# A transformer on one core: PSUM banks handed out by estimated time, two-bank scores, outputs transposed back in row tiles

## The chip, the cores and the metric

One core of one Trainium2 chip runs the whole program in one launch. The metric is the device time in microseconds, the median of several runs. TensorE multiplies matrices into PSUM (8 banks of 128 partitions by 512 float32 here); VectorE, ScalarE and GpSimd take the results out and compute between; SyncE starts the DMAs.

## The reference

Four transformer layers act on x of 8 sequences of 128 tokens by 128 features, in float32. Each layer has self attention, cross attention to a context of 128 tokens by 96 features, and an MLP of width 512, each with a normalization modulated by a condition, and a residual. All attentions have 16 heads.

```python
def attend(q, k, v):                        # 16 heads of 8 (layers 0, 3) or of 64 (layers 1, 2)
    p = softmax(einsum('bhnd,bhmd->bhnm', q, k) * HD ** -0.5)
    return einsum('bhnm,bhmd->bhnd', p, v)
for layer in range(4):
    x = x + attend(*qkv(modulate(ln(x)))) @ Wo           # layer 1 rotates q and k (rope)
    x = x + attend(q(modulate(ln(x))), *kv(ctx)) @ Wo    # layer 1 too
    h = modulate(ln(x))
    x = x + (gelu(h @ W1 + b1) @ W2 + b2)                # layer 2: (h @ Wa + ba) * gelu(h @ Wg + bg)
```

## The kernel before

The 8 sequences go as 4 pairs; a pair's attention is cut into 4 quads of 4 heads, and each quad has one slot, so there are 128 slots: 32 narrow (heads of 8), 32 wide with rope, 32 wide without ("plain"), 32 narrow. In slot n TensorE applies the probabilities of quad n-2, makes the scores of quad n, transposes the shifted scores of quad n-1, projects the queries and keys of quad n+2 and, for wide quads, transposes the outputs of quad n-2 back; the normalizations, value and output projections and the MLPs are put at the end of chosen slots. VectorE takes the row maximum of the scores and subtracts it, ScalarE takes the exponents and copies projections out of PSUM, GpSimd rotates the queries and keys of the rope layer. Four PSUM banks hold the scores, and the other four are a ring that all other products pass through in a fixed round. Every engine runs its own list in order, and TensorE waits, before it writes a bank, until the reader of what was there is done.

Of the kernel before, what the change touches and what calls it, by code (L numbers as in the profile page):

```python
# [30 lines left out]
GELU = [ACT.Gelu, ACT.Gelu, ACT.Gelu, ACT.Gelu_apprx_tanh]  # L31

# [56 lines left out]
START, END = -3, SLOTS + 7  # L89
# [11 lines left out]
def up_slot(i):  # L101
    return attention_out_slot(i - PAIRS) + 3


def norm_slot(i):
    return up_slot(i) - 1 if is_mlp(i) else FIRST[i] - lead(i) - 1


def out_slot(i):
    return up_slot(i) + 1 if is_mlp(i) else attention_out_slot(i)  # L110


def up_group(i):

    return 1 if GLU[layer_of(i)] else 2
# [26 lines left out]
def up_at(n):  # L142
    return [i for i in MLP_ITEMS if up_slot(i) == n]


def down_at(n):
    return [i for i in MLP_ITEMS if out_slot(i) == n]
# [6 lines left out]
OUT_ORDER = [i for n in range(START, END) for i in outs_at(n) + down_at(n)]  # L154
# [14 lines left out]
SCORE, RING_AT, RING = 0, 4, 4  # L169


def ring_places():


    at, there, places = 0, [None] * RING, {}

    def place(key, banks=1):
        nonlocal at
        if at + banks > RING:
            at = 0  # L180
# [6 lines left out]
    for n in range(START, END):  # L187
        if n - 2 in WIDE_NO:
# [12 lines left out]
        if n in CTX_NORM_AT:  # L201
            place(("ctx_norm", CTX_NORM_AT[n]))
            place(("ctx_proj", CTX_NORM_AT[n]))
        for i in norms_at(n):
            place(("norm", i))
        for m in wide_qk_at(n):
            place(("qk", m, 0))
            place(("qk", m, 1))
        for i in narrow_qk_at(n):
            place(("qk8", i))  # L210
        if n - 2 in WIDE_NO:
            place(("back", n - 2))
# [6 lines left out]
        for i in outs_at(n) + down_at(n):  # L219
            place(("out", i))  # L220
        for i in up_at(n):
            for u in range(F // up_group(i)):
                place(("up", i, u))
    return places
# [33 lines left out]
def build(nc, x, ctx, small, mod_weights, weights, out):  # L258
# [3 lines left out]
    with ExitStack() as stack:  # L262
# [82 lines left out]
        def ring(key):  # L345
            return ps[:, RING_AT + PLACE[key][0], :]
# [65 lines left out]
        up_projected = sem("up_projected")  # L412
        gate_ready = sem("gate_ready")
# [6 lines left out]
        def taken(key):  # L420

            kind, i = key[0], key[1]
            if kind == "mod":
                return mod_taken, i + 1
            if kind == "heads":
                return o64_ready, WIDE_NO[i] + 1
# [6 lines left out]
            if kind == "back":  # L433
                return oT_ready, WIDE_NO[i] + 1
            if kind == "out":
                return x_ready, OUT_NO[i] + 1
            if kind == "up":
                if i in GLU_MLP:
                    return glu_ready, F * GLU_MLP[i] + key[2] + 1
                return hidden_ready, F * PLAIN_MLP[i] + up_group(i) * (key[2] + 1)  # L440
# [61 lines left out]
        def _(pool):  # L502
# [89 lines left out]
            for n in range(START, END):  # L592
                for m in wide_qk_at(n):
                    if m in ROPE_NO:
                        rotate(m)
                for i in narrow_qk_at(n):
                    mask_k(i)
                if n == START + 1:
                    pool.wait_ge(rest_loaded, 16)
                    add_bias(0)  # L600
                for i in range(1, PAIRS):
                    if norm_slot(i) == n + 3:
                        normalize(i)
# [3 lines left out]
                for i in outs_at(n) + down_at(n):  # L607
                    if i + PAIRS < ITEMS:
                        normalize(i + PAIRS)
                        add_bias(i + PAIRS)  # L610

        @block.scalar
        def _(act):
# [32 lines left out]
            def take_back(n):  # L646
                i, q = QUAD[n]
                e = ATT_ITEM[i]
                act.wait_ge(back_turned, WIDE_NO[n] + 1)
                if q == 0:  # L650
                    wait_oT(e)
                nc.scalar.copy(oT[e % 2][:, 2 * q:2 * q + 2, :], ring(("back", n)).rearrange("p (g c) -> p g c", g=2)  # L652
                               ).then_inc(oT_ready, 1)

            def gelu(i):
                e, layer = MLP_ITEM[i], layer_of(i)
                for f in range(F):

                    act.wait_ge(up_projected, F * e + (f // up_group(i) + 1) * up_group(i))
# [5 lines left out]
                    g = up_group(i)  # L665
                    if GLU[layer]:
                        nc.scalar.activation(gate[e % 2][:, f, :], ring(("up", i, f))[:, W:2 * W], GELU[layer],
                                             bias=bias).then_inc(gate_ready, 1)
                    else:
                        nc.scalar.activation(hidden[e % 2][:, f, :], ring(("up", i, f // g))[:, f % g * W:(f % g + 1) * W], GELU[layer],  # L670
                                             bias=bias).then_inc(hidden_ready, 1)

# [61 lines left out]
            for n in range(START, END):  # L734
# [22 lines left out]
                for i in up_at(n):  # L757
                    gelu(i)

        @block.vector  # L760
        def _(dve):
# [46 lines left out]
            def score_blocks():  # L808
                return ps[:, SCORE:SCORE + 4, 0:W].rearrange("p h (b m) -> p h b m", b=NB)

            def take_top(n):
                k = QUAD_NO[n]
                dve.wait_ge(scores_ready, k + 1)
                nc.vector.tensor_reduce(top[k % 2][:].rearrange("p (h b) -> p h b", b=NB), score_blocks(), AX.X,  # L814
                                        ALU.max).then_inc(top_ready, 1)

            def shift(n):
                k = QUAD_NO[n]
                dve.wait_ge(top_ready, k + 1)
                if k >= 2:  # L820

                    dve.wait_ge(turned_ready, k - 1)
                nc.vector.tensor_tensor(shifted[k % 2][:].rearrange("p (h b) m -> p h b m", b=NB), score_blocks(),  # L823
                                        top[k % 2][:].rearrange("p (h b) -> p h b", b=NB).unsqueeze(3)
                                        .to_broadcast([P, 4, NB, P]), ALU.subtract).then_inc(shifted_ready, 1)

            def divide(n):
                k, at = WIDE_NO[n], RING_AT + PLACE["heads", n][0]
                o = ps[:, at:at + 2, 0:4 * (HALF + 1)].rearrange("p b (h d) -> p b h d", d=HALF + 1)
# [45 lines left out]
            def glu(i):  # L875
                e, k, layer = MLP_ITEM[i], GLU_MLP[i], layer_of(i)
                for f in range(F):
                    dve.wait_ge(gate_ready, F * k + f + 1)
                    at = layer * 2 * F + f
                    nc.vector.scalar_tensor_tensor(out=hidden[e % 2][:, f, :], in0=ring(("up", i, f))[:, 0:W],  # L880
# [16 lines left out]
            for n in range(START, END):  # L897
# [18 lines left out]
                for i in outs_at(n) + down_at(n):  # L916
# [3 lines left out]
                for i in up_at(n):  # L920
                    if i in GLU_MLP:
                        glu(i)

        @block.tensor
        def _(pe):
# [18 lines left out]
            def scores(n):  # L944
                k, (i, q) = QUAD_NO[n], QUAD[n]
                if k:

                    pe.wait_ge(shifted_ready, k)
                if is_narrow(i):
# [28 lines left out]
            def apply_probs(n):  # L978
                k, (i, q) = QUAD_NO[n], QUAD[n]
                e, at = WIDE_ITEM[i], RING_AT + PLACE["heads", n][0]  # L980
# [3 lines left out]
                for b in range(NB):  # L984
                    for h in range(4):
                        for half in range(2):
                            rows = slice(HALF * half, HALF * half + HALF)
                            last = mm(ps[rows, at + b, h * (HALF + 1):(h + 1) * (HALF + 1)], probsT[k % 2][:, NB * h + b, rows],  # L988
# [35 lines left out]
            def mlp_up(i):  # L1024
                s, p = divmod(i, PAIRS)
                layer = layer_of(i)
                pe.wait_ge(weights_loaded[s], 16)
                pe.wait_ge(hT_ready, NORMT_NO[i] + 1)
                g = up_group(i)
                for f in range(F):  # L1030
                    if f % g == 0:
                        dst = await_place(("up", i, f // g))
                    for j in range(2 if GLU[layer] else 1):

                        at = j if GLU[layer] else f % g
# [111 lines left out]
            def project_out(i):  # L1147
# [5 lines left out]
                else:  # L1153
                    pe.wait_ge(oT_ready, WIDE_NO[FIRST[i] + QUADS - 1] + 1)
# [10 lines left out]
            for n in range(START, END):  # L1165
# [33 lines left out]
                for i in down_at(n):  # L1199
                    mlp_down(i)  # L1200
                for i in up_at(n):
                    mlp_up(i)
# [136 lines left out]
```

## Time and profile before

| what | value |
| --- | --- |
| time, median of 3 runs | 799.8 us (798.21 to 802.27) |
| the profiled execution's own time, its span | 798.32 us, 796.5 us |
| TensorE matmuls busy | 722.5 us, 91% of the span |
| VectorE, ScalarE, GpSimd busy | 505.5, 420.5, 342.4 us |
| the chain that ended last | TensorE 76%, VectorE 10%, ScalarE 5%, issue 4%, GpSimd 3% |
| granted TensorE clock | 0.998 of full speed |

The chain is followed back from the last instruction, each time to what released it or to the instruction before it on its engine, so its shares say on which engine the path to the end lies. Busy times count an engine's instructions without overlap between them; a matmul's own duration (its mean) is longer than its share of the busy time where neighbours overlap.

### The profile page before, as it was taken

What the parts mean: (1) busy time and instruction counts of PE and PEld (TensorE: products, weight loads), DVE (VectorE), ACT (ScalarE), POOL (GpSimd) and SP (SyncE); (2) the same over time, 40 slices, a digit from 0 to 9 for tenths busy, and PEclk for the clock granted to TensorE, in tenths of its full rate; (3) what the DMA queues carried; (4) which work ended last, traced back from release to release, by engine and by line L of the source; (5) the groups of instructions that cost most, each with busy time, mean ns of one, the idle gap of its engine ahead of it and who ended that gap; (6) DMA issues with size and microseconds to landing.
All of it is one profiled execution on the core that took longest, in us unless ns stands there. A gap on an engine that the chain in (4) does not pass through costs nothing.

```text
span 796.5 us, 23985 instructions
## 1 busy us (share of the span) xinstructions
PE 722.5 (91%) x10024; PEld 590.4 (74%) x10024; DVE 505.5 (63%) x884; ACT 420.5 (53%) x828; POOL 342.4 (43%) x565
## 2 busy tenths in 40 slices
PE   5998988899989899899999999999999989888875
PEld 4776666687778778787878888888888877666664
DVE  4699887675765765656535445546445568889761
ACT  2455666556444444546465454445456457455663
POOL 5245335988877877856502201101102314523311
PEclk9999999999999999999999999999999999999999
DMA  8320000000000020000002000000000000000000
GB/s 323 150 105 5 3 2 2 2 2 2 2 1 3 2 107 2 2 2 2 3 9 99 2 2 2 2 2 2 2 2 1 2 2 2 2 2 2 9 8 14
DMA packets 5673, 17.70 MB, mean 22 GB/s; under 512 B 1472, under 2 KB 3776, under 8 KB 4800
## 3 DMA queue, kind: packets, MB, share of 16 engines
q1 hardware_dynamic: 5568, 16.18, 5.5%
q8 instruction: 81, 1.33, 0.7%
q14 instruction: 24, 0.20, 0.1%
HBM read 15.65 MB, written 0.52 MB: 20 GB/s over the span
## 4 chain that ended last, share of the span: by engine, by line
PE 76%; DVE 10%; ACT 5%; issue 4%; POOL 3%; DMA 0%; ACTq 0%; POOLq 0%; DVEq 0%
PE ps L988 9%; PE ps L1157 8%; PE ps L1100 8%; PE ps L1012 7%; PE ps L1136 7%; PE ps L1101 7%; PE ps L956 5%; PE ps L1036 5%; DVE top L814 4%; PE ps L974 4%; DVE shifted L823 4%; PE ps L965 4%; PE ps L1049 3%; PE ps L1000 2%; PE ps L1120 2%
## 5 line engine op out<-in xcount | busy, mean ns | idle before, releaser
L631 ACT ACTIVATE probsT<-ps 128x512 f32<-128x512 f32 x256 | 139.0, 594 | 270.2 <-PE ps L1012 270.1
L814 DVE TENSOR_REDUCE top<-ps 128x8 f32<-128x1024 f32 x128 | 156.6, 1224 | 45.0 <-PE ps L956 26.7
L823 DVE TENSOR_TENSOR shifted<-ps,top 128x1024 f32<-128x1024 f32 x128 | 156.7, 1224 | 4.4
L517 POOL TENSOR_TENSOR var_eps<-mean_var,epsilon 128x2 f32<-128x2 f32 x48 | 9.5, 199 | 268.8 <-DVE mean_var L773 268.8
L572 POOL TENSOR_TENSOR qk<-unrotated,small_sb 128x512 f32<-128x512 f32 x64 | 80.5, 1279 | 45.4 <-ACT unrotated L704 45.3
L988 PEld LDWEIGHTS ps<-v,probsT 128*64 128x64 f32 x2048 | 65.9, 137 | 38.1 <-DVE by_cos L860 16.0
L988 PE MATMUL ps<-v,probsT 128*64 128x65 f32 x2048 | 73.8, 224 | 20.1 <-DVE by_cos L860 10.1
L1012 PE MATMUL ps<-small_sb,shifted 64*128 64x64 f32 x2048 | 90.2, 228 | 0.6
L888 DVE TENSOR_TENSOR xs<-ps,xs 128x256 f32<-128x256 f32 x48 | 20.4, 424 | 104.7 <-PE ps L1157 86.6
L1012 PEld LDWEIGHTS ps<-small_sb,shifted 64*128 64x128 f32 x2048 | 76.1, 140 | 12.7 <-issue 1.6
L587 POOL TENSOR_SCALAR unrotated<-k,small_sb,zero 128x256 f32<-128x256 f32 x64 | 34.8, 561 | 107.9 <-ACT k L721 107.9
L1100 PE MATMUL ps<-hT,wide_w 128*128 128x256 f32 x256 | 80.4, 395 | 0.7 <-ACT probsT L631 0.7
L578 POOL TENSOR_TENSOR qk<-by_cos,qk 128x512 f32<-128x512 f32 x64 | 80.0, 1272 | 0.0
L831 DVE RECIPROCAL inv<-ps 128x8 f32<-128x8 f32 x64 | 12.8, 200 | 93.3 <-PE ps L988 93.0
L1157 PEld LDWEIGHTS ps<-wide_w,oT 128*128 128x128 f32 x512 | 59.6, 192 | 9.0 <-issue 7.3
L1157 PE MATMUL ps<-wide_w,oT 128*128 128x128 f32 x512 | 59.8, 275 | 1.6 <-ACT oT L652 1.6
L1000 PE MATMUL ps<-probsT,v 128*32 128x128 f32 x1024 | 41.7, 280 | 20.0 <-ACT probsT L631 19.3
L956 PE MATMUL ps<-unrotated,q 32*128 32x128 f32 x1024 | 48.0, 303 | 4.8 <-DVE shifted L823 2.0
L956 PEld LDWEIGHTS ps<-unrotated,q 32*128 32x128 f32 x1024 | 35.5, 191 | 20.1 <-DVE shifted L823 12.0
L622 ACT COPY heads<-ps 128x256 f32<-128x256 f32 x64 | 23.9, 374 | 47.7 <-PE ps L1000 46.7
L1000 PEld LDWEIGHTS ps<-probsT,v 128*32 128x32 f32 x1024 | 25.1, 109 | 32.4 <-issue 16.0
L1100 PEld LDWEIGHTS ps<-hT,wide_w 128*128 128x128 f32 x256 | 43.3, 189 | 7.2 <-ACT probsT L631 1.1
(108 smaller groups left out, 1317.7 us busy)
## 6 DMA issues: line engine op xcount, KB each, us to landing
wide_w<-weights_dram SPq DMA_DIRECT2D x4, 2048.0 KB, 8.2
w_sb<-weights_dram SPq DMA_DIRECT2D x3, 512.0 KB, 11.9
wide_w<-mod_w_dram SPq DMA_DIRECT2D x1, 1408.0 KB, 10.2
small_sb<-small_dram SPq DMA_DIRECT2D x1, 1233.5 KB, 7.2
w_sb<-weights_dram SPq DMA_DIRECT2D x4, 256.0 KB, 11.0
w_sb<-weights_dram SPq DMA_DIRECT2D x1, 768.0 KB, 13.4
xs<-x_dram SPq DMA_DIRECT2D x4, 128.0 KB, 3.1
out_dram<-xs SPq DMA_DIRECT2D x4, 128.0 KB, 1.8
```

The costliest lines, as they stand in the source:

```text
L572: nc.gpsimd.tensor_tensor(qk[c][:, 1 - j, :].rearrange("p (j n) -> p j n", n=P), unrotated[u][:, j, :].rearrange("p (j n) -> p j n", n=P), ...
L578: nc.gpsimd.tensor_tensor(qk[c][:, j, :], by_cos[u][:, j, :], qk[c][:, j, :], op).then_inc(rotated_ready, 1)
L631: nc.scalar.activation(probsT[k % 2][:, :, HALF * half:HALF * half + HALF], ring(("turned", n, half)).rearrange("p (j n) -> p j n", n=HALF ...
L814: nc.vector.tensor_reduce(top[k % 2][:].rearrange("p (h b) -> p h b", b=NB), score_blocks(), AX.X, ALU.max).then_inc(top_ready, 1)
L823: nc.vector.tensor_tensor(shifted[k % 2][:].rearrange("p (h b) m -> p h b m", b=NB), score_blocks(), top[k % 2][:].rearrange("p (h b) -> p ...
L956: last = mm(ps[:, SCORE + r, cols], q8[e % 2][rows, cols], k_masked[e % 2][rows, q, cols], start=True, stop=True)
L988: last = mm(ps[rows, at + b, h * (HALF + 1):(h + 1) * (HALF + 1)], probsT[k % 2][:, NB * h + b, rows], v64[e % 2][:, b, 4 * q + h, :], sta ...
L1000: last = mm(dst[GROUP * r:GROUP * r + GROUP, b * P:(b + 1) * P], v8[e % 2][:, b, 4 * r + q, :], probsT[k % 2][:, NB * r + b, :], start=Tru ...
L1012: last = nc.tensor.transpose(dst[half][:, j * HALF:(j + 1) * HALF], shifted[k % 2][rows, j, :], ident[rows, rows])
L1100: mm(dst[:, 0:W], weight(s, "q")[:, cols], hT[p][:], start=True, stop=True)
L1101: mm(dst[:, W:2 * W], weight(s, "k")[0:depth, cols], kv[0:depth, :], start=True, stop=True).then_inc(qk_projected, 1)
L1157: last = mm(dst[:, b * P:(b + 1) * P], oT[e % 2][:, g, b * P:(b + 1) * P], weight(sub(i), "o")[:, g * P:(g + 1) * P], start=(g == 0), stop ...
```

## The change

- The PSUM banks are handed out by a small model: each product has an assumed length on TensorE and an assumed time until it is taken, and it goes into the bank (or adjacent two) that by this model is free first.
- In the plain wide layer the scores lie in two banks instead of four, 512 columns of each; the other two are lent to the shared banks, which are six there. The order of the eight blocks within `shifted` and `probsT` follows.
- In that layer the outputs are transposed back in eight calls on 64 rows, the two halves of the rows into two banks, instead of four calls on 128 rows, and ScalarE copies them in two parts.
- The MLP's up projection moves: in layers 0, 1 and 3 it is in the slot of its normalization, one slot earlier than before, and its down projection in the slot after it. Where that slot is narrow (four of the sixteen MLPs) the up projection is split over two slots, and ScalarE copies its parts with the bias added and then takes one GELU over all of them. In layer 2 the normalization moves one slot later, into the slot of the up projection.

```diff
-def up_slot(i):
-    return attention_out_slot(i - PAIRS) + 3
+def up_slot(i, half=0):
+    at = attention_out_slot(i - PAIRS) + (3 if GLU[layer_of(i)] else 2)
+    return at + half if in_halves(i) else at
+def in_halves(i):
+    at = attention_out_slot(i - PAIRS) + 2
+    return not GLU[layer_of(i)] and at in QUAD and is_narrow(QUAD[at][0])
+def down_slot(i):
+    return up_slot(i, 1) + 1
 def norm_slot(i):
-    return up_slot(i) - 1 if is_mlp(i) else FIRST[i] - lead(i) - 1
+    return up_slot(i) if is_mlp(i) else FIRST[i] - lead(i) - 1
...
-SCORE, RING_AT, RING = 0, 4, 4
+BANKS, SCORE, RING_AT = 8, 0, 4
+PLAIN_SLOTS = sorted(PLAIN_NO)
+LENT, LENT_AT, BACK_AT = (2, 3), PLAIN_SLOTS[0], PLAIN_SLOTS[-1]
+BACK_NO = numbered((n, half) for n in WIDE_SLOTS for half in range(2 if n in PLAIN_NO else 1))
+LENGTH = {"mod": 1.2, "heads": 1.0, "heads8": 0.55, "turned": 0.3, "back8": 0.25, "ctx": 0.3, "ctx_norm": 0.3, "ctx_proj": 0.45,
+          "norm": 0.25, "qk": 0.87, "qk8": 0.87, "back": 0.45, "o8": 0.25, "v": 0.43, "v8": 0.45, "out": 1.8, "up": 0.9}
+TAKEN = {"mod": 1.5, "heads": 1.0, "heads8": 0.8, "turned": 1.2, "back8": 0.8, "ctx": 0.6, "ctx_norm": 0.8, "ctx_proj": 0.8,
+         "norm": 1.0, "qk": 1.6, "qk8": 1.3, "back": 0.9, "o8": 1.5, "v": 0.9, "v8": 1.5, "out": 1.5, "up": 2.5}
+WIDE_SCORES, NARROW_SCORES, NARROW_SLOT = 1.0, 0.6, 3.3
 def ring_places():
-    at, there, places = 0, [None] * RING, {}
+    never = 1e9
+    there, free, places, now = [None] * BANKS, [never] * RING_AT + [0.0] * (BANKS - RING_AT), {}, 0.0
     def place(key, banks=1):
-        nonlocal at
-        if at + banks > RING:
-            at = 0
-        places[key] = (at, [there[b] for b in range(at, at + banks)])
-        for b in range(at, at + banks):
-            there[b] = key
-        at = (at + banks) % RING
+        nonlocal now
+        at = min((range(r, r + banks) for r in range(BANKS + 1 - banks)), key=lambda some: max(free[r] for r in some))
+        places[key] = (at, [there[r] for r in at])
+        now = max([now] + [free[r] for r in at]) + LENGTH[key[0]]
+        for r in at:
+            there[r], free[r] = key, now + TAKEN[key[0]]
...
+        if n == BACK_AT + 1:
+            places["scores", n] = (LENT, [there[r] for r in LENT])
+        if n in QUAD:
+            now += WIDE_SCORES if n in WIDE_NO else NARROW_SCORES
+        if n == LENT_AT:
+            for r in LENT:
+                there[r], free[r] = ("scores", n - 1), now
+        if n == BACK_AT:
+            for r in LENT:
+                free[r] = never
...
+                if n in PLAIN_NO:
+                    for half in range(2):
+                        dst = oT[e % 2][:, 2 * q:2 * q + 2, :].rearrange("p g (b h n) -> p h (g b) n", b=NB, n=HALF)[:, half]
+                        nc.scalar.copy(dst, ring(("back", n, half))[:, 0:W].rearrange("p (j n) -> p j n", n=HALF)
+                                       ).then_inc(oT_ready, 1)
...
+            def take_up(i, half):
+                e, c, layer = MLP_ITEM[i], HALVES_MLP[i], layer_of(i)
+                act.wait_ge(up_projected, F * e + F // 2 * (half + 1))
+                if half == 0 and e >= 2:
+                    act.wait_ge(out_projected, OUT_NO[MLP_ITEMS[e - 2]] + 1)
+                for u in range(F // 2):
+                    f = F // 2 * half + u
+                    at = layer * 2 * F + f
+                    nc.scalar.activation(hidden[e % 2][:, f, :], ring(("up", i, half, 0))[:, u * W:(u + 1) * W], ACT.Identity,
+                                         bias=small_part("h_b")[:, at:at + 1]).then_inc(up_copied, 1)
+                if half == 1:
+                    act.wait_ge(up_copied, F * c + F)
+                    nc.scalar.activation(hidden[e % 2][:], hidden[e % 2][:], GELU[layer]).then_inc(hidden_ready, F)
...
-            def score_blocks():
-                return ps[:, SCORE:SCORE + 4, 0:W].rearrange("p h (b m) -> p h b m", b=NB)
+            def score_blocks(n):
+                banks = 2 if n in PLAIN_NO else 4
+                return ps[:, SCORE:SCORE + banks, 0:8 // banks * P].rearrange("p h (b m) -> p h b m", m=P)
...
-                                last = mm(ps[:, SCORE + 2 * j + h, b * P:(b + 1) * P], qk[c][rows, j, b * P:(b + 1) * P],
+                                at = NB * j + b
+                                last = mm(ps[:, SCORE + h, at * P:(at + 1) * P], qk[c][rows, j, b * P:(b + 1) * P],
                                           qk[c][rows, j, W + b * P:W + (b + 1) * P], start=True, stop=True)
...
             def turn_back(n):
                 k = WIDE_NO[n]
-                dst = await_place(("back", n))
+                halves = 2 if n in PLAIN_NO else 1
+                dst = [await_place(("back", n, half)) for half in range(halves)]
                 pe.wait_ge(o64_ready, k + 1)
+                N = P // halves
                 for g in range(2):
                     for b in range(NB):
-                        last = nc.tensor.transpose(dst[:, (NB * g + b) * P:(NB * g + b + 1) * P],
-                                                   o64[k % 2][:, b, g * P:(g + 1) * P], ident)
+                        for half in range(halves):
+                            rows = slice(N * half, N * half + N)
+                            last = nc.tensor.transpose(dst[half][:, (NB * g + b) * N:(NB * g + b + 1) * N],
+                                                       o64[k % 2][rows, b, g * P:(g + 1) * P], ident[rows, rows])
                 last.then_inc(back_turned, 1)
```

## Rows read from the trace of the kernel before

**Rows 1.** Busy by stretch: us, then PE, PEld, DVE, ACT, POOL busy (instructions), clock, DMA.

```profile
220.00:400.00 180.00, 168.19 (x2398) 140.64 (x2397) 111.56 (x174) 87.35 (x166) 127.44 (x140) 1.00 0.04 14
400.00:600.00 200.00, 194.86 (x2357) 164.99 (x2356) 99.84 (x159) 104.59 (x196) 26.60 (x65) 1.00 0.03 12
```

**Rows 2.** TensorE groups: line, operation, tiles, shapes, count; busy us, mean ns; idle before.

```profile
L1012 PE MATMUL ps<-small_sb,shifted 64*128 64x64 f32 x2048 | 90.2, 228 | 0.6
...
L1120 PE MATMUL ps<-small_sb,o 128*128 128x128 f32 x256 | 38.5, 272 | 0.0
```

**Rows 3.** TensorE's waits: line, who ended them; us in total, times, longest.

```profile
PE ps L988 <- DVE by_cos L860: 10.1, 10, 1.0
PE ps L988 <- issue: 6.3, 7, 1.1
...
PE ps L988 <- ACT qk L712: 3.1, 11, 0.3
```

More of the change, by code:

```diff
@@ L88 @@
 GLU_MLP = numbered(i for i in MLP_ITEMS if GLU[layer_of(i)])
-START, END = -3, SLOTS + 7
+START, END = -3, SLOTS + 8
 def lead(i):
@@ L139, in back8_at, with ups_at, downs_at @@
     return [i for i in NARROW_ITEMS if out_slot(i) == n]
[L142 to L147, printed above, removed]
+def ups_at(n):
+    return [(i, half) for i in MLP_ITEMS for half in range(2) if up_slot(i, half) == n]
+def downs_at(n):
+    return [i for i in MLP_ITEMS if down_slot(i) == n]
 def outs_at(n):
     return [i for i in ATT_ITEMS if out_slot(i) == n]
-OUT_ORDER = [i for n in range(START, END) for i in outs_at(n) + down_at(n)]
+HALVES_MLP = numbered(i for i in MLP_ITEMS if in_halves(i))
+OUT_ORDER = [i for n in range(START, END) for i in outs_at(n) + downs_at(n)]
 OUT_NO = numbered(OUT_ORDER)
@@ L211, in ring_places @@
         if n - 2 in WIDE_NO:
-            place(("back", n - 2))
+            for half in range(2 if n - 2 in PLAIN_NO else 1):
+                place(("back", n - 2, half))
         if n - 2 in NARROW_NO:
@@ L218, in ring_places @@
             place(("v8", i))
-        for i in outs_at(n) + down_at(n):
+        for i in outs_at(n) + downs_at(n):
             place(("out", i))
-        for i in up_at(n):
-            for u in range(F // up_group(i)):
-                place(("up", i, u))
+        for i, half in ups_at(n):
+            for u in range(F // 2 if i in GLU_MLP else 1):
+                place(("up", i, half, u))
+        if n in NARROW_NO:
+            now = max(now, began + NARROW_SLOT)
     return places
@@ L345, in ring, with ring_pair, block_no @@
         def ring(key):
-            return ps[:, RING_AT + PLACE[key][0], :]
+            return ps[:, PLACE[key][0][0], :]
+        def ring_pair(key):
+            at = PLACE[key][0][0]
+            return ps[:, at:at + 2, :]
+        def block_no(n, h, b):
+            return 4 * (h % 2) + NB * (h // 2) + b if n in PLAIN_NO else NB * h + b
         small_loaded = sem("small_loaded")
@@ L412, in build @@
         up_projected = sem("up_projected")
+        up_copied = sem("up_copied")
         gate_ready = sem("gate_ready")
@@ L424, in taken @@
                 return mod_taken, i + 1
+            if kind == "scores":
+                return shifted_ready, QUAD_NO[i] + 1
             if kind == "heads":
@@ L433, in taken @@
             if kind == "back":
-                return oT_ready, WIDE_NO[i] + 1
+                return oT_ready, BACK_NO[i, key[2]] + 1
             if kind == "out":
@@ L438, in taken @@
                 if i in GLU_MLP:
-                    return glu_ready, F * GLU_MLP[i] + key[2] + 1
-                return hidden_ready, F * PLAIN_MLP[i] + up_group(i) * (key[2] + 1)
+                    return glu_ready, F * GLU_MLP[i] + F // 2 * key[2] + key[3] + 1
+                if in_halves(i):
+                    return up_copied, F * HALVES_MLP[i] + F // 2 * (key[2] + 1)
+                return hidden_ready, F * PLAIN_MLP[i] + F // 2 * (key[2] + 1)
             if kind == "ctx":
@@ L606, in _ @@
                     normalize_ctx(CTX_SCALE_AT[n])
-                for i in outs_at(n) + down_at(n):
+                for i in outs_at(n) + downs_at(n):
                     if i + PAIRS < ITEMS:
@@ L651, in take_back, with gelu @@
                     wait_oT(e)
-                nc.scalar.copy(oT[e % 2][:, 2 * q:2 * q + 2, :], ring(("back", n)).rearrange("p (g c) -> p g c", g=2)
-                               ).then_inc(oT_ready, 1)
-            def gelu(i):
+                if n in PLAIN_NO:
[3 more added lines that the diff above has]
+                                       ).then_inc(oT_ready, 1)
+                else:
+                    nc.scalar.copy(oT[e % 2][:, 2 * q:2 * q + 2, :], ring(("back", n, 0)).rearrange("p (g c) -> p g c", g=2)
+                                   ).then_inc(oT_ready, 1)
+            def gelu(i, half):
                 e, layer = MLP_ITEM[i], layer_of(i)
-                for f in range(F):
-                    act.wait_ge(up_projected, F * e + (f // up_group(i) + 1) * up_group(i))
+                for u in range(F // 2):
+                    f = F // 2 * half + u
+                    act.wait_ge(up_projected, F * e + (f + 1 if GLU[layer] else F // 2 * (half + 1)))
                     if f == 0 and e >= 2:
@@ L664, in gelu @@
                     bias = small_part("h_b")[:, at:at + 1]
-                    g = up_group(i)
                     if GLU[layer]:
-                        nc.scalar.activation(gate[e % 2][:, f, :], ring(("up", i, f))[:, W:2 * W], GELU[layer],
+                        nc.scalar.activation(gate[e % 2][:, f, :], ring(("up", i, half, u))[:, W:2 * W], GELU[layer],
                                              bias=bias).then_inc(gate_ready, 1)
                     else:
-                        nc.scalar.activation(hidden[e % 2][:, f, :], ring(("up", i, f // g))[:, f % g * W:(f % g + 1) * W], GELU[layer],
+                        nc.scalar.activation(hidden[e % 2][:, f, :], ring(("up", i, half, 0))[:, u * W:(u + 1) * W],
+                                             GELU[layer],
                                              bias=bias).then_inc(hidden_ready, 1)
+            def take_up(i, half):
[3 more added lines that the diff above has]
+                    act.wait_ge(out_projected, OUT_NO[MLP_ITEMS[e - 2]] + 1)
+                for u in range(F // 2):
+                    f = F // 2 * half + u
+                    at = layer * 2 * F + f
[4 more added lines that the diff above has]
+                    nc.scalar.activation(hidden[e % 2][:], hidden[e % 2][:], GELU[layer]).then_inc(hidden_ready, F)
             def take_ctx(p):
@@ L756, in _ @@
                     take_v(i, part)
-                for i in up_at(n):
-                    gelu(i)
+                for i, half in ups_at(n):
+                    if in_halves(i):
+                        take_up(i, half)
+                    else:
+                        gelu(i, half)
         @block.vector
@@ L813, in take_top @@
                 dve.wait_ge(scores_ready, k + 1)
-                nc.vector.tensor_reduce(top[k % 2][:].rearrange("p (h b) -> p h b", b=NB), score_blocks(), AX.X,
+                banks = 2 if n in PLAIN_NO else 4
+                nc.vector.tensor_reduce(top[k % 2][:].rearrange("p (h b) -> p h b", h=banks), score_blocks(n), AX.X,
                                         ALU.max).then_inc(top_ready, 1)
@@ L822, in shift @@
                     dve.wait_ge(turned_ready, k - 1)
[L823 to L825 removed]
+                banks = 2 if n in PLAIN_NO else 4
+                nc.vector.tensor_tensor(shifted[k % 2][:].rearrange("p (h b) m -> p h b m", h=banks), score_blocks(n),
+                                        top[k % 2][:].rearrange("p (h b) -> p h b", h=banks).unsqueeze(3)
+                                        .to_broadcast([P, banks, 8 // banks, P]), ALU.subtract).then_inc(shifted_ready, 1)
             def divide(n):
[L828 to L829 removed]
+                k = WIDE_NO[n]
+                o = ring_pair(("heads", n))[:, :, 0:4 * (HALF + 1)].rearrange("p b (h d) -> p b h d", d=HALF + 1)
                 dve.wait_ge(heads_ready, QUAD_NO[n] + 1)
@@ L873, in take_v8, with glu @@
                                         bias.unsqueeze(1).to_broadcast([P, NB, H, 8]), ALU.add).then_inc(v8_ready, 1)
-            def glu(i):
+            def glu(i, half):
                 e, k, layer = MLP_ITEM[i], GLU_MLP[i], layer_of(i)
-                for f in range(F):
+                for u in range(F // 2):
+                    f = F // 2 * half + u
                     dve.wait_ge(gate_ready, F * k + f + 1)
                     at = layer * 2 * F + f
-                    nc.vector.scalar_tensor_tensor(out=hidden[e % 2][:, f, :], in0=ring(("up", i, f))[:, 0:W],
+                    nc.vector.scalar_tensor_tensor(out=hidden[e % 2][:, f, :], in0=ring(("up", i, half, u))[:, 0:W],
                                                    scalar=small_part("h_b")[:, at:at + 1], in1=gate[e % 2][:, f, :],
@@ L915, in _ @@
                     take_ctx_stats(CTX_STATS_AT[n])
-                for i in outs_at(n) + down_at(n):
+                for i in outs_at(n) + downs_at(n):
                     add_residual(i)
@@ L919, in _ @@
                         take_stats(i + PAIRS)
-                for i in up_at(n):
+                for i, half in ups_at(n):
                     if i in GLU_MLP:
-                        glu(i)
+                        glu(i, half)
         @block.tensor
@@ L948, in scores @@
                     pe.wait_ge(shifted_ready, k)
+                if ("scores", n) in PLACE:
+                    await_place(("scores", n))
                 if is_narrow(i):
@@ L987, in apply_probs @@
                             rows = slice(HALF * half, HALF * half + HALF)
-                            last = mm(ps[rows, at + b, h * (HALF + 1):(h + 1) * (HALF + 1)], probsT[k % 2][:, NB * h + b, rows],
+                            last = mm(ps[rows, at[b], h * (HALF + 1):(h + 1) * (HALF + 1)], probsT[k % 2][:, block_no(n, h, b), rows],
                                       v64[e % 2][:, b, 4 * q + h, :], start=True, stop=True)
@@ L1022, in turn_back8, with mlp_up @@
                 last.then_inc(back8_turned, 1)
-            def mlp_up(i):
+            def mlp_up(i, half):
                 s, p = divmod(i, PAIRS)
                 layer = layer_of(i)
[L1027 to L1032, printed above, removed]
+                if half == 0:
+                    pe.wait_ge(weights_loaded[s], 16)
+                    pe.wait_ge(hT_ready, NORMT_NO[i] + 1)
+                for u in range(F // 2):
+                    f = F // 2 * half + u
+                    if GLU[layer] or u == 0:
+                        dst = await_place(("up", i, half, u))
                     for j in range(2 if GLU[layer] else 1):
-                        at = j if GLU[layer] else f % g
+                        at = j if GLU[layer] else u
                         last = mm(dst[:, at * W:(at + 1) * W], weight(s, "w1")[:, (j * F + f) * P:(j * F + f + 1) * P], hT[p][:],
@@ L1198, in _ @@
                     project_out(i)
-                for i in down_at(n):
+                for i in downs_at(n):
                     mlp_down(i)
-                for i in up_at(n):
-                    mlp_up(i)
+                for i, half in ups_at(n):
+                    mlp_up(i, half)
 def pack_weights(inputs):
```

11 lines of the change are left out of this document (6 added, 5 removed).

## The prediction

> TensorE bounds the kernel where the change acts. From 400 to 600 us, nearly all of it the plain wide layer, it is busy 194.9 of 200 us, while VectorE has 99.8 and ScalarE 104.6 [rows 1]. What leaves TensorE there leaves the end.
>
> The surest term is the transposing back. Today it is four full transposes a slot: 256 calls, 38.5 us, so 0.60 us a slot. The transposes of the probabilities already run as pairs of row tiles: 16 calls a slot, 90.2 us over 128 slots, so 0.70 us for eight pairs [rows 2]. Four pairs should then take between 0.35 us (in proportion) and 0.43 us (one call's 228 ns, then three steps of (705 - 228) / 7 = 68 ns). An estimate of 0.17 to 0.25 us saved in each of 32 plain slots gives 5.5 to 8 us, say 6.5.
>
> The second term is waiting for a bank. Ahead of the output matmuls TensorE waits 10.1 us for the cosine products, 3.1 us for the query and key copies and 6.3 us for nothing named [rows 3]. Six shared banks should end nearly all of the copies' part, and taking the bank that is free first some of the cosine's, though there the back copy comes free at almost the same time. I count 6 us of these 19.5.
>
> What is added lies mostly off the path: two back copies instead of one and, for four MLPs, four plain copies ahead of one GELU, all on ScalarE, which is little over half busy. The MLP's earlier slot moves work that no one waits for, since its result has slots of slack. The sum is 799.8 - 6.5 - 6 = 787.3 us.
>
> The strongest way to the other side is that the fixed order of free banks, made from guessed lengths, ties TensorE to slower readers in the rope and narrow layers: 0.2 us more in each of 96 slots would cost 19 us and end near 806 us after the 12.5 gained.
>
> I predict 787 us, 8 times in 10 between 778 and 797. Chances: faster by over 0.5% 0.82, within 0.5% 0.10, slower 0.08.

## The result

The kernel after takes 806.75 us (median of 8 runs, 803.9 to 809.7) against 800.93 us before (8 runs): the ratio is 1.0076 with a 95% interval of 1.0051 to 1.0101. It is slower by 0.8%. The profiled execution took 809.5 us, its span is 807.7 us, and its mean granted TensorE clock is 0.979 of full speed, where the one before had 0.998. Two executions of the last variant below, of 858.84 us (at a granted clock of 0.825) and 1504.12 us, were slow ones and enter no ratio.

The busy time by stretch, after; the columns are those of [rows 1] (us, then PE, PEld, DVE, ACT, POOL busy, granted clock, DMA):

```profile
110.00:155.00 45.00, 38.84 (x510) 30.36 (x510) 28.49 (x55) 27.89 (x54) 19.90 (x41) 0.89 0.01 2
...
220.00:400.00 180.00, 173.98 (x2472) 144.94 (x2472) 113.64 (x177) 92.44 (x175) 131.68 (x144) 1.00 0.04 14
400.00:600.00 200.00, 198.79 (x2532) 163.78 (x2530) 102.93 (x163) 105.70 (x220) 28.90 (x70) 1.00 0.03 12
...
760.00:808.00 48.00, 31.54 (x318) 24.84 (x314) 16.04 (x34) 19.69 (x39) 5.78 (x14) 0.82 0.03 9
```

The same first and last stretch before:

```profile
110.00:155.00 45.00, 38.29 (x524) 29.10 (x521) 30.40 (x59) 28.84 (x58) 26.72 (x47) 1.00 0.01 2
...
760.00:808.00 48.00, 24.04 (x274) 18.83 (x273) 13.29 (x31) 16.80 (x34) 5.80 (x14) 0.96 0.03 9
```

In the two wide stretches TensorE stands idle less than in [rows 1]: 6.0 us of 180 where it was 11.8, and 1.2 us of 200 where it was 5.1. The new thing is in the narrow stretches: the clock is 0.89 where it was 1.00, and 0.82 in the last one where it was 0.96.

TensorE's groups that answer [rows 2], and its waits that answer [rows 3], after; ahead of them the products of the probabilities with the values, which are the output matmuls, before and after:

```profile
L988 PE MATMUL ps<-v,probsT 128*64 128x65 f32 x2048 | 73.8, 224 | 20.1 <-DVE by_cos L860 10.1
...
L1073 PE MATMUL ps<-v,probsT 128*64 128x65 f32 x2048 | 73.8, 224 | 10.5 <-issue 5.6
```

```profile
L1097 PE MATMUL ps<-small_sb,shifted 64*128 64x64 f32 x2048 | 90.2, 228 | 0.3 <-ACT heads L673 0.2
...
L1211 PE MATMUL ps<-small_sb,o 128*128 128x128 f32 x128 | 19.2, 272 | 0.0
...
L1211 PE MATMUL ps<-small_sb,o 64*128 64x64 f32 x256 | 14.8, 234 | 0.7 <-issue 0.7
```

```profile
PE ps L1106 <- ACT heads L673: 6.7, 4, 1.7
PE ps L1073 <- issue: 5.6, 10, 1.3
...
PE ps L1122 <- ACT hT L766: 3.9, 6, 1.3
...
PE ps L1073 <- ACT qk L786: 1.2, 2, 0.6
```

The half calls of the transposing back are shorter in busy time, 14.8 us over 32 slots or 0.46 us a slot, where the whole ones have 19.2 us or 0.60 us. The wait for the cosine products, 10.1 us in [rows 3], is gone, and all waits ahead of the output matmuls (L988 before, L1073 after) fell from 20.1 to 10.5 us. New are four waits, 6.7 us in all, ahead of the transposing back of the narrow attention's outputs (L1106), and they are at the four places where an MLP is split: there these outputs go into the bank out of which ScalarE copies the heads. New too are six waits of an up projection for its normalization (L1122): 0.52 us at the first half of each of the four split MLPs, 0.52 us at one gated MLP, and 1.34 us in the tail.

To see where the time went, here is the start of the transposing of the shifted scores, once in each slot, read from the two timelines:

| slot | before, us | after, us | after is later by | in this stretch |
| --- | --- | --- | --- | --- |
| 23 | 105.69 | 106.34 | 0.65 | |
| 31 | 145.81 | 153.50 | 7.69 | +7.0: two split MLPs |
| 71 | 464.09 | 460.78 | -3.31 | -11.0: rope layer, first plain slots |
| 95 | 639.75 | 636.17 | -3.58 | -0.3: plain slots |
| 119 | 738.36 | 738.78 | 0.42 | +4.0: back to narrow slots |
| 127 | 774.57 | 781.49 | 6.92 | +6.5: two split MLPs |
| end of span | 796.5 | 807.7 | 11.2 | +4.3: the tail |

The wide layers gain 11.3 us. The two stretches with split MLPs lose 13.5 us, the tail 4.3 us and the return to narrow slots 4.0 us. Of the 4.0 us, 1.6 us go with a fall of the clock near 649 us, under the output projection: three variants below, whose clock stays at 1.00 there, lose 2.4 us in this stretch. Of the cause of these 2.4 us the trace shows one wait of 0.52 us of a gated MLP for its normalization, which now stands in the slot of its up projection; the rest stays open.

The place of the first loss, on TensorE's timeline after (start, us, engine, line; in brackets the idle time before and who ended it):

```profile
114.93 0.71 PE L1097 MATMUL ps<-small_sb,shifted 64*128 64x64 f32 x16
117.39 0.44 PE L1106 MATMUL ps<-small_sb,o 128*128 128x128 f32 x2 [1.75 <-ACT heads L673]
117.66 0.61 PE L1197 MATMUL ps<-hT,w_sb 128*128 128x256 f32 x2
118.11 0.60 PE L1198 MATMUL ps<-ctxT,w_sb 96*128 96x256 f32 x2
119.30 0.69 PE L1220 MATMUL ps<-small_sb,heads 128*128 128x128 f32 x2 [0.59 <-ACT probsT L682]
120.14 1.19 PE L1249 MATMUL ps<-w_sb,oT 128*128 128x128 f32 x4 [0.16 <-ACT oT L695]
121.12 3.62 PE L1135 MATMUL ps<-w_sb,hidden 128*128 128x128 f32 x16
```

What ScalarE does in the same stretch, after:

```profile
113.81 0.84 ACT L741 ACTIVATE hidden<-ps,small_sb 128x256 f32<-128x256 f32 x2
...
114.72 1.28 ACT L745 ACT_TABLE_LOAD   x1
...
116.02 1.06 ACT L745 ACTIVATE hidden<-hidden 128x1024 f32<-128x1024 f32 x1
...
116.98 0.35 ACT L673 COPY heads<-ps 128x256 f32<-128x256 f32 x1
117.35 1.28 ACT L682 ACT_TABLE_LOAD   x1
...
118.65 1.09 ACT L682 ACTIVATE probsT<-ps 128x512 f32<-128x512 f32 x2
```

When TensorE ends its transposes at 115.6 us, ScalarE, which has made its two plain copies, is in the load of the GELU's table; the wide GELU, the copy of the heads and another table load are still to come before the exponents, which begin at 118.65. And the 16 matmuls of the MLP's second product take 3.62 us there; the same 16 take 1.95 us at the next split MLP. Some waiting stood there before, too, 0.78 and 0.41 us:

```profile
116.69 0.44 PE L1129 MATMUL ps<-small_sb,heads 128*128 128x128 f32 x2 [0.78 <-ACT probsT L631]
117.53 0.68 PE L1157 MATMUL ps<-w_sb,oT 128*128 128x128 f32 x4 [0.41 <-ACT oT L644]
```

The clock of that place, after, in steps of 4 us:

```profile
112.00:116.00 4.00, 3.54 (x56) 2.46 (x56) 3.09 (x5) 3.89 (x7) 0.00 (x0) 1.00 0.02 6
116.00:120.00 4.00, 2.01 (x8) 1.15 (x8) 1.52 (x2) 3.96 (x8) 0.00 (x0) 0.83 0.00 0
120.00:124.00 4.00, 3.86 (x18) 3.89 (x19) 1.59 (x7) 0.74 (x2) 3.02 (x6) 0.50 0.00 0
```

A lull in which TensorE is busy 2.0 of 4 us, ScalarE 3.96 of 4, and then four microseconds at 0.50, the lower of the two levels. The clock falls near 143, 750 and 771 us as well, at the other three split MLPs (steps of 4 us show 0.76, 0.76 and 0.50 at the lowest), and besides near 649 us and in the tail.

### The profile page after: what moved, and what is told of

It is laid out like the page before. It is cut to its first block, busy times and chain, and to the rows that moved or that the text cites. A ratio compares the mean times of both kernels' runs of the same rounds, so it can differ in the third digit from the quotient of the medians.

```text
span 807.7 us, 24281 instructions
## 1 busy us (share of the span) xinstructions
PE 736.1 (91%) x10152; PEld 595.0 (74%) x10152; DVE 505.6 (63%) x884; ACT 426.5 (53%) x864; POOL 341.9 (42%) x565
## 3 DMA queue, kind: packets, MB, share of 16 engines
q8 instruction: 82, 1.34, 0.7%
## 4 chain that ended last, share of the span: by engine, by line
PE 79%; DVE 9%; ACT 6%; issue 5%; POOL 1%; DMA 0%; ACTq 0%; SPq 0%; POOLq 0%; DVEq 0%
PE ps L1073 9%; PE ps L1249 9%; PE ps L1186 8%; PE ps L1097 7%; PE ps L1227 7%; PE ps L1187 7%; PE ps L1040 5%; PE ps L1122 4%; PE ps L1059 4%; PE ps L1049 4%; PE ps L1135 4%; DVE top L894 4%; DVE shifted L904 4%; PE ps L1211 3%; PE ps L1085 2%
## 5 line engine op out<-in xcount | busy, mean ns | idle before, releaser
L1097 PEld LDWEIGHTS ps<-small_sb,shifted 64*128 64x128 f32 x2048 | 76.1, 140 | 12.4 <-issue 1.2
L1073 PEld LDWEIGHTS ps<-v,probsT 128*64 128x64 f32 x2048 | 65.3, 137 | 25.5 <-issue 13.9
L1073 PE MATMUL ps<-v,probsT 128*64 128x65 f32 x2048 | 73.8, 224 | 10.5 <-issue 5.6
L1249 PEld LDWEIGHTS ps<-wide_w,oT 128*128 128x128 f32 x512 | 61.2, 196 | 8.6 <-issue 8.6
L1249 PE MATMUL ps<-wide_w,oT 128*128 128x128 f32 x512 | 61.5, 280 | 1.3 <-ACT oT L706 1.3
L1040 PEld LDWEIGHTS ps<-unrotated,q 32*128 32x128 f32 x1024 | 35.5, 191 | 20.0 <-DVE shifted L904 11.2
L941 DVE TENSOR_TENSOR by_cos<-ps,small_sb 128x512 f32<-128x512 f32 x64 | 43.0, 687 | 11.4 <-ACT unrotated L778 10.0
## 6 DMA issues: line engine op xcount, KB each, us to landing
w_sb<-weights_dram SPq DMA_DIRECT2D x4, 256.0 KB, 11.2
w_sb<-weights_dram SPq DMA_DIRECT2D x1, 768.0 KB, 13.5
```

What stands on the lines that cost most here:

```text
L1040: last = mm(ps[:, SCORE + r, cols], q8[e % 2][rows, cols], k_masked[e % 2][rows, q, cols], start=True, stop=True)
L1073: last = mm(ps[rows, at[b], h * (HALF + 1):(h + 1) * (HALF + 1)], probsT[k % 2][:, block_no(n, h, b), rows], v64[e % 2][:, b, 4 * q + h, : ...
L1097: last = nc.tensor.transpose(dst[half][:, j * HALF:(j + 1) * HALF], shifted[k % 2][rows, j, :], ident[rows, rows])
L1249: last = mm(dst[:, b * P:(b + 1) * P], oT[e % 2][:, g, b * P:(b + 1) * P], weight(sub(i), "o")[:, g * P:(g + 1) * P], start=(g == 0), stop ...
```

## The experiments

Theory A is that the split MLPs cost the time: ScalarE comes late, TensorE waits, and its clock falls. Theory B is that the bank order from guessed lengths costs it, above all by putting the narrow outputs that are transposed back into the bank that ScalarE empties last.

### halves_undone: the four MLPs whole again

```diff
-    at = attention_out_slot(i - PAIRS) + (3 if GLU[layer_of(i)] else 2)
-    return at + half if in_halves(i) else at
+    at = attention_out_slot(i - PAIRS)
+    return at + (3 if GLU[layer_of(i)] or in_narrow(i) else 2)
 def in_halves(i):
+    return False
+def in_narrow(i):
...
-    return up_slot(i) if is_mlp(i) else FIRST[i] - lead(i) - 1
+    return up_slot(i) - in_narrow(i) if is_mlp(i) else FIRST[i] - lead(i) - 1
```

> The changed kernel, with the four MLPs beside narrow slots put back as they were: up projection whole, one slot later, four GELUs out of PSUM, no plain copies. Theory A: splitting these MLPs puts ScalarE's copies, table load and one wide GELU so late that TensorE waits, and its granted clock then falls to half; by the slot starts of the two traces the kernel after loses 7.0 us over slots 24 to 30 and 6.5 us from slot 119 to slot 126, so the time should fall by about 11 to 14 us from 806.8, to 793 to 796, and the half-clock stretches near 120, 143, 750 and 771 us should be gone. Theory B: the bank order from guessed lengths makes TensorE wait for slow readers, wherever the MLPs stand: the time stays within 4 us of 806.8.

Measured: 794.33 us (5 runs), ratio to before 0.993 (0.9907 to 0.9954). That is 12.4 us less than the kernel after, as theory A has it; theory B falls. From slot 23 to 31 this kernel loses 0.0 us on the kernel before, and from 119 to 127 as little; the four half-clock stretches named are gone, though in this execution the clock fell near 38 and 56 us instead.

### halves_alone: the split put into the kernel before

```diff
-    return [i for i in MLP_ITEMS if up_slot(i) == n]
+    whole = [(i, range(F)) for i in MLP_ITEMS if up_slot(i) == n and not in_halves(i)]
+    return whole + [(i, range(2 * u, 2 * u + 2)) for i in MLP_ITEMS for u in range(2) if up_slot(i) - 1 + u == n and in_halves(i)]
...
+                if in_halves(i):
+                    return up_copied, F * HALVES_MLP[i] + F // 2 * (key[2] + 1)
```

with the function that copies the two parts and takes one GELU as in the kernel after, and the banks in the old round.

> The kernel before, with only the split of the four MLPs beside narrow slots: half an up projection in each of two slots, two plain copies each, then one GELU over all; banks in the old fixed round, everything else as it was. Theory A (the split itself is what costs): slower than the kernel before by 8 to 14 us, 809 to 815 us, with half-clock stretches after these MLPs. Theory B (the new bank order is what costs, above all that the transposed heads go into the bank that ScalarE empties last): within 3 us of the kernel before, 798 to 804 us.

Measured: 812.19 us (4 runs), ratio 1.0142 (1.0117 to 1.0168), 10.7 us over the 801.45 us of before on the same chip. The split alone makes the kernel before slower, with the banks in the old round. Its TensorE timeline at the first place:

```profile
116.22 0.44 PE L1049 MATMUL ps<-small_sb,o 128*128 128x128 f32 x2
118.03 0.70 PE L1139 MATMUL ps<-hT,w_sb 128*128 128x256 f32 x2 [1.37 <-ACT heads L634]
...
119.94 0.44 PE L1157 MATMUL ps<-small_sb,heads 128*128 128x128 f32 x2 [0.78 <-ACT probsT L643]
120.78 0.68 PE L1185 MATMUL ps<-w_sb,oT 128*128 128x128 f32 x4 [0.41 <-ACT oT L656]
121.30 1.95 PE L1077 MATMUL ps<-w_sb,hidden 128*128 128x128 f32 x16
```

The narrow outputs (L1049) pass at once, and the wait comes one product later: 1.37 + 0.78 + 0.41 = 2.56 us, where the kernel after has 1.75 + 0.59 + 0.16 = 2.50 us. Here the bank decides which product waits, not how long. The second product took 1.95 us, since the clock did not fall at this place; so the slots show the waits by themselves, 1.22 us later at slot 23 and 5.36 us at slot 31, which is 2.07 us for each of the two. The half-clock stretches that theory A expected came after one of the four only, the last, with 0.50 from 780 to 784 us; the two split MLPs of the last layer cost 6.68 us with it, and 4.14 + 6.68 = 10.8 us is the whole loss.

### filled_wait: work that is not used, in the waits

```diff
+                for m in HALVES_MLP:
+                    if up_slot(m, 1) == n - 1:
+                        pe.wait_ge(*taken(("up", m, 1, 0)))
+                        for _ in range(14):
+                            mm(ring(("up", m, 1, 0))[:, 0:P], ident, ident, start=True, stop=True)
                 for i in back8_at(n):
                     turn_back8(i)
```

> The changed kernel with 14 more matmuls of 128x128 on TensorE, whose results are not used, at each of the four places where it waits 1.5 to 1.75 us for the copy of the heads behind the wide GELU. They take no wait away. Theory A1, that more than half of what the four places cost is the clock falling to half after the lull: the clock stays whole there, the second products of these MLPs take 1.95 us again and not 3.5, and the time falls by 5 to 8 us, to 799 to 802 us. Theory A2, that the waits alone cost it: the time stays at 806.8 us or rises by up to 2 us.

Measured: 803.08 us (10 runs), ratio 1.0025 (1.0008 to 1.0042), 3.7 us less than the kernel after. TensorE at the first place:

```profile
115.41 3.39 PE L1270 MATMUL ps<-small_sb 128*128 128x128 f32 x28
118.64 0.38 PE L1106 MATMUL ps<-small_sb,o 128*128 128x128 f32 x2
...
119.97 0.68 PE L1249 MATMUL ps<-w_sb,oT 128*128 128x128 f32 x4
120.49 1.95 PE L1135 MATMUL ps<-w_sb,hidden 128*128 128x128 f32 x16
```

The clock is 1.00 from 112 to 132 us, and the second product is back at 1.95 us. The 14 fillers run as 28 calls and take 3.4 us, longer than the wait was, but the output projection (L1249) starts no later than in the kernel after, 119.97 against 120.14 us, since ScalarE's exponents and the copy behind them, which it needs, end only at 119.83 us. By the slots the two stretches lose 4.35 and 4.07 us here, 5.1 us less than the 13.5 us of the kernel after. So the clock is 3.7 to 5.1 us of the loss and the waits the larger part, some 8.4 us: theory A1 (more than half) and theory A2 (nothing) both miss.

### back_whole: the plain layer's outputs transposed back as before

```diff
-BACK_NO = numbered((n, half) for n in WIDE_SLOTS for half in range(2 if n in PLAIN_NO else 1))
+BACK_NO = numbered((n, half) for n in WIDE_SLOTS for half in range(1))
...
-                halves = 2 if n in PLAIN_NO else 1
+                halves = 1
```

and one copy on ScalarE for the two.

> The changed kernel with the outputs of the plain layer transposed back as before: four calls on 128 rows into one bank and one copy on ScalarE. Theory C, from the starts of the calls in the two traces: the eight half calls are shorter (0.46 against 0.60 us of busy time) but TensorE starts the next calls 0.05 to 0.15 us later, at the changes to half rows and back, so nothing was saved; the time stays within 3 us of 806.8 or falls by up to 3. Theory D, the prediction's: the row tiles save 4.5 to 8 us, so undoing them costs that and the time is 811 to 815 us.

Measured: 804.67 us (9 runs), ratio 1.004 (1.0022 to 1.0057), 2.1 us less than the kernel after. Theory C holds, D falls; the two intervals overlap a little, so that the half calls lose is clearer from the slots below than from the times. A plain slot with a value projection, first after, then with the outputs transposed whole:

```profile
518.47 0.59 PE L1187 MATMUL ps<-ctxT,wide_w 96*128 96x256 f32 x2
519.00 0.46 PE L1211 MATMUL ps<-small_sb,o 64*128 64x64 f32 x8
519.39 1.98 PE L1227 MATMUL ps<-wide_w,ctxT 96*128 96x512 f32 x4
521.30 1.15 PE L1073 MATMUL ps<-v,probsT 128*64 128x65 f32 x32
```

```profile
514.45 0.59 PE L1181 MATMUL ps<-ctxT,wide_w 96*128 96x256 f32 x2
514.88 0.60 PE L1205 MATMUL ps<-small_sb,o 128*128 128x128 f32 x4
515.32 1.88 PE L1221 MATMUL ps<-wide_w,ctxT 96*128 96x512 f32 x4
517.13 1.15 PE L1067 MATMUL ps<-v,probsT 128*64 128x65 f32 x32
```

What counts is the way from one start to the next. The whole calls start 0.43 us after the last projection (L1181) ahead of them and the half calls 0.53 us after theirs (L1187); the value projection lasts to the next group 1.81 us after whole calls and 1.91 us after half ones. From the last projection to the next slot's first product it is 2.83 us with half calls and 2.68 us with whole ones; in a slot without a value projection it is 0.92 us (513.48 to 514.40) and 0.97 us (531.70 to 532.67). Four slots of a pair thus lose 2 x 0.15 - 2 x 0.05 = 0.20 us by the half calls, and from 470 to 590 us the kernel after also waits twice, 1.2 us in all, for the query and key copies, where this one waits for nothing. Eight times 0.20 and 1.2 make 2.8 us, and from slot 71 to slot 95 this kernel is 2.87 us faster than the kernel after.

### halves_tail_undone: the last layer's other two MLPs one slot later too

```diff
-    return not GLU[layer_of(i)] and at in QUAD and is_narrow(QUAD[at][0])
+    return not GLU[layer_of(i)] and (at not in QUAD or is_narrow(QUAD[at][0]))
```

This is in_narrow, on top of the four whole MLPs.

> The changed kernel with the four split MLPs whole again and one slot later, as in the run before, and with the last layer's other two MLPs one slot later again too, so that the down projection of the third pair comes after the last attention's output projection and not ahead of it. Theory E: that down projection, 2.0 us, stands on the only path that is left at the end; from slot 127 to the end the kernel before took 21.9 us and the kernel with only the split undone 24.8 us, so the time falls by 2 to 4 us from 794.3, to 790 to 792. Theory F: the end's path is set by the last pair's normalization and its own MLP, and the third pair's order does not matter: within 1 us of 794.3.

Measured: 791.83 us (4 runs), ratio 0.9884 (0.9856 to 0.9912). The time lies where theory E has it; this interval and the one with only the split undone overlap a little, and the slots tell more: from slot 127 to the end it is 22.0 us where it was 24.8. TensorE's end, with only the split undone, and then with the tail's order undone as well:

```profile
774.91 2.02 PE L1139 MATMUL ps<-w_sb,hidden 128*128 128x128 f32 x16
776.77 0.38 PE L1110 MATMUL ps<-small_sb,o 128*128 128x128 f32 x2
777.71 0.68 PE L1253 MATMUL ps<-w_sb,oT 128*128 128x128 f32 x4 [0.55 <-ACT oT L699]
782.38 0.66 PE L1165 MATMUL ps<-small_sb,normed 128*128 128x128 f32 x2 [3.99 <-POOL normed L586]
```

```profile
773.84 0.38 PE L1110 MATMUL ps<-small_sb,o 128*128 128x128 f32 x2
775.28 0.68 PE L1253 MATMUL ps<-w_sb,oT 128*128 128x128 f32 x4 [1.06 <-ACT oT L699]
775.80 1.95 PE L1139 MATMUL ps<-w_sb,hidden 128*128 128x128 f32 x16
779.96 0.41 PE L1165 MATMUL ps<-small_sb,normed 128*128 128x128 f32 x2 [2.21 <-POOL normed L586]
```

Slot 127 starts at 768.7 us in both. In the first, the third pair's second product goes ahead of the last attention's transposing and output projection, on which the last normalization hangs; in the second it runs while that normalization is waited for anyway, and the normalization's transposes start 2.4 us earlier. The edit moves that MLP's up projection as well, which in the first stands ahead of the last attention's last probabilities and waits 1.34 us there for its own normalization; what the second product does by itself was not tried.

### all_three_undone: that, and the outputs transposed whole

The edits of the last two together.

> The same as the run beside it, and the outputs of the plain layer also transposed back as before, in four calls on 128 rows and one copy. What is left of the change is then the bank order, the two-bank scores with six shared banks, and the earlier slots of the MLPs beside wide slots. If the half calls lose 0.13 us a slot, as slots 71 to 95 of the run with them undone alone show, it is 2 to 4 us faster than the run beside it, 786 to 789 us, and the part that is left gains 12 to 14 us on the kernel before. If the prediction's row tiles save time, it is slower than the run beside it, by 4 us or more.

Measured: 786.89 and 788.54 us, two runs, ratio 0.9837 (0.9801 to 0.9873). By the ratios that is 0.0047 or 3.8 us less than with the whole transposes left out, as expected, though the two intervals overlap. What is left of the change, the bank order, the two-bank scores with six shared banks and the moved slots of the MLPs beside wide slots, gains 1.6%, 13 us, on the kernel before. Which of these three gives how much was not taken apart.

## Why the prediction was wrong

The prediction was 787 us, a gain; measured were 806.75 us, a loss of 0.8%. The main cause is the split of the four MLPs that lie beside narrow slots. With these four whole again and one slot later, and all else as changed, the kernel took 794.33 us, 12.4 us less; without the split the change would so have gained 6.6 us on the 800.93 us before. With the split alone put into the kernel before, it took 812.19 us, 10.7 us more than that kernel did on the same chip.

The step that failed: "What is added lies mostly off the path", with the four plain copies and one GELU "all on ScalarE, which is little over half busy". The 104.6 of 200 us was ScalarE's mean over a plain wide stretch; the split MLPs run in narrow slots. In the 4 us in question (116 to 120 us) ScalarE is busy 3.96 us, and it is TensorE that waits. The slot that takes the first half of the up projection lasts 4.90 us where it lasted 3.35 us: 1.1 us more of matmuls, and 0.52 us of waiting until ScalarE has brought the normalized input. The slot with the other half lasts 3.69 us where it lasted 4.84 us, so TensorE comes to the next slot about 1 us earlier; ScalarE then has 0.84 us of copies, 1.28 us of table load and 1.06 us of GELU to do where it had 1.28 and 1.57 us, and after them the heads' copy and the load of the exponents' table. TensorE waits 2.5 us there, where it waited 1.2 us before. With the split put into the kernel before, at a place where the clock did not fall, each split MLP cost 2.07 us in this way. How much of that is the plain copies and how much the half that comes a slot earlier was not taken apart: the split was only put in or taken out whole.

The second part of that cost was not in the prediction at all: after the lull TensorE's granted clock fell to 0.50, its lower level of 1.2 GHz (for 3.4 to 6.8 us at each of the four places, an estimate from the clocks in steps of 4 us, where a step at 0.83 is counted as a third at the lower level), and the 16 matmuls of the MLP's second product took up to 3.62 us where they take 1.95 us. With unused matmuls put into the four waits the clock stayed whole there and the kernel took 803.08 us. So of the 12.4 us the clock is about 4 us (5 us by the starts of the slots) and the waits are the rest, 8.4 us by the starts of the slots. The Trainium skill, "TensorE: Matmul & The Clock Gate", section "A second HAM failure mode: psum-queue depth-cycling", tells of a kernel whose TensorE stands idle briefly but often between groups of matmuls while it cycles through PSUM, and whose clock goes back and forth between its two levels. This case agrees in part: waits of 1.75, 0.59 and 0.16 us were followed by 0.50, but with the split put into the kernel before, waits of 1.37, 0.78 and 0.41 us left the clock at 1.00, so brief waits alone do not tell when it falls.

"The MLP's earlier slot moves work that no one waits for" failed in the tail as well. There the third pair's second product, 2 us, went ahead of the last attention's output projection, on which the rest of the program hangs, and its up projection went ahead of that attention's last probabilities, where it waits 1.34 us for its own normalization. With the split undone, putting both back too brought the ratio to the kernel before from 0.993 (0.9907 to 0.9954) to 0.9884 (0.9856 to 0.9912), and the way from the last slot to the end from 24.8 to 22.0 us.

The surest term, that transposing the outputs back in row tiles saves 5.5 to 8 us, was wrong in its sign. The busy time did fall, from 0.60 to 0.46 us a slot, not quite to the 0.35 to 0.43 us that were forecast. But TensorE started the half calls 0.10 us later after the full-height matmuls (those on 128 rows) ahead of them, and the next full-height group took 0.10 us longer to its successor. In the slots with a value projection the way to the next product is 2.83 us with half calls and 2.68 us with whole ones. With whole calls and all else as changed the kernel took 804.67 us, 2.1 us less; from slot 71 to slot 95, all plain, it took 2.9 us less, 1.2 us of it two waits for query and key copies that were gone. The error was to price a group by its busy time, and to take that price from the eight pairs in a row of the shifted scores, whose ends weigh less, at another place of the slot.

The bank waits, put at 6 us of 19.5, were right in kind and too small. TensorE's waits ahead of the output matmuls fell from 20.1 to 10.5 us; the 10.1 us for the cosine products are gone, and the slots of the rope layer and the first plain ones run 11 us faster. With the split, the tail's order and the row tiles all undone the kernel took 786.89 and 788.54 us, ratio 0.9837; so the banks, together with the moved MLPs beside wide slots, gain 13 us, and which of them gives how much was not taken apart. That this lies at the 787 us of the prediction is chance: that sum had 6 us from the banks and 6.5 us from row tiles, and here there are 13 us and no row tiles.

The way to the other side that the prediction named, a bank order that ties TensorE to slower readers in rope and narrow layers, was not what happened; that its price ended near 806 us, where the measured 806.75 us lies, is chance. The order did put the narrow outputs that are transposed back into the bank that ScalarE empties last, and the largest new wait in the profile, 6.7 us in four, stands there. But with the split in the kernel before, whose banks go in the old round, the same time was waited at the next products, 2.56 us against 2.50 us at the first place.

## What to carry to other kernels

An engine's busy share over a stretch doesn't say whether it has room at one place: look at the few microseconds in which the new work falls, and ask who waits for what comes behind it in that engine's order. On ScalarE a table load (1.28 us here) and the function behind it stand as one block in front of all later work, and moving away the matmuls that cover the block leaves TensorE waiting for it. Price a group of matmuls by the way from one start to the next among its own neighbours, not by busy time, and before moving work "that no one waits for", look at the end of the program, where each engine has one thing left to wait for.

## What the runs showed of the hardware

- The clock's fall is not the same in each run. Eight runs of the kernel after had mean granted clocks of 0.979 to 0.985 and took 809.7 to 803.9 us, a lower clock always with a longer time. The kernel before had 0.998 at 798.1 us and 0.991 at 800.4 to 802.5 us. With the split put into the kernel before, a lull with 1.85 of 4 us busy left the clock at 1.00, where one of 2.01 of 4 us in the kernel after was followed by 0.50. Why one lull costs the clock and another doesn't was not settled.
- Changing between matmuls on 128 rows and on 64 rows cost TensorE about 0.10 us each way beside full-height groups. The kernel before shows it too: the first full-height projection pair behind the 64-row transposes of the shifted scores takes 0.53 us to its successor (543.35 to 543.88 us), the next but one 0.43 us (544.32 to 544.75 us). Where the probabilities' products came next, whose weights are 64 columns wide, the way was shorter by 0.05 us with half calls, 0.92 us against 0.97 us.
- Float32 matmuls of 128x128 written as 14 appear as 28 calls and took 3.39 us, 0.12 us each, while four float32 transposes of the same size are four calls and take 0.44 us to the next start.
- A change of table on ScalarE cost what its load shows, 1.28 us: the exponents start 1.30 us after the load does. The Trainium skill, "ScalarE: Activation LUTs", section "What ACT_TABLE_LOAD costs", gives about 1283 ns for the load, and the trace agrees: 1283 ns is the mean of every group of loads in it. It adds a drain of about 1380 ns to each change; no such gap stands in these rows, where the load starts 0.02 us after the copy ahead of it has ended, and the measurement decides.
